# Gate rows made between the low parts of probabilities on GpSimd, in an attention and expert block

## What was changed

The five gate operations move behind `zv_low` in GpSimd's list, one behind each of its five low parts of probabilities. The operations, their operands and the semaphores stay as they are.

```diff
-            gate, sign, size = gate_rows[:, :], gate_sign[:, :], gate_size[:, :]
-            pool.wait_ge(act_took, act_takes.index("mods2") + 1)
-            pool.tensor_scalar(sign, gate, 0.0, 2.0, ALU.is_ge, ALU.mult).then_inc(gate_steps, 1)
...
-            pool.wait_ge(gate_steps, 4)
-            pool.tensor_tensor(gate, size, sign, ALU.mult).then_inc(gate_steps, 1)
 
             pool.wait_ge(zv_high_ok, 1)
             pool.tensor_tensor(zv_low[:, :, :], z_aug[:, :, :], zv_high[:, :, :].bitcast(F32), ALU.subtract
                                ).then_inc(zv_low_ok, 1)
 
-            for s in POOL_LOW:
+            gate, sign, size = gate_rows[:, :], gate_sign[:, :], gate_size[:, :]
+
+            def gate_step(n):
+
+                if n == 0:
+                    pool.wait_ge(act_took, act_takes.index("mods2") + 1)
+                    ins = pool.tensor_scalar(sign, gate, 0.0, 2.0, ALU.is_ge, ALU.mult)
+                else:
+                    pool.wait_ge(gate_steps, n)
+                if n == 1:
+                    ins = pool.tensor_scalar(sign, sign, -1.0, None, ALU.add)
+                elif n == 2:
+                    ins = pool.tensor_tensor(size, gate, sign, ALU.mult)
+                elif n == 3:
+                    ins = pool.tensor_scalar(size, size, TOP, None, ALU.max)
+                elif n == 4:
+                    ins = pool.tensor_tensor(gate, size, sign, ALU.mult)
+                ins.then_inc(gate_steps, 1)
+
+            for n, s in enumerate(POOL_LOW):
                 low_part(pool, "pool", s)
+                gate_step(n)
             pool.wait_ge(x_in[0], 16)
             pool.tensor_copy(y[:, :, :], x[:, 0:QT, :]).then_inc(y_ok, 1)
```

## The computation

```python
mod = (_silu(c) @ wmod).reshape(1, 6, 1, -1)
sa, ca, ga, sb, cb, gb = (mod[:, i] for i in range(6))
ga = (2 * (ga >= 0) - 1) * jnp.maximum(jnp.abs(ga), 0.25)     # the gates
gb = (2 * (gb >= 0) - 1) * jnp.maximum(jnp.abs(gb), 0.25)
h = _layernorm(x) * (1 + ca) + sa
x = x + ga * attention(h, W_qkv, W_out)          # 16 heads of 64, 2048 tokens, float32
h = _layernorm(x) * (1 + cb) + sb
x = x + gb * experts(h, Wg, W1, W2, W3)          # 8 experts, top 2, silu(h W1) * (h W2), W3
```

## Where the time went without the edit

| What | Value |
|---|---|
| time, median of 3 runs | 291.37 us (291.23 to 291.99) |
| profiled execution: time, and span of its slowest core | 291.74 us, 290.2 us |
| TensorE, VectorE, ScalarE, GpSimd busy, share of the span | 92%, 72%, 61%, 30% |
| the chain that ended last: TensorE, VectorE, issue, ScalarE | 83%, 5%, 4%, 3% |
| TensorE busy from 75 to 280 us | 203.43 of 205 us |
| the five gate operations on GpSimd, in order | 1.10, 0.87, 0.74, 0.85, 0.73 us |
| GpSimd's waits ahead of its low parts of steps 2 to 5 | 2.68, 4.49, 2.26, 2.31 us |
| GpSimd's product of gate and output weights, two halves | 61.56 to 66.51 us |
| granted TensorE clock of the cores, mean over the span | 0.993 to 0.994; cores 2 and 6 1.000 |
| spans of cores 2 and 6, and of the other six | 288.0 and 287.5, 288.8 to 290.2 us |

### Profiler output for the unedited kernel

The page is one execution under the profiler, slowest core; times in us unless marked ns, Lnnn a source line. Parts: engine busy times, 40 slices in busy tenths (PEclk is TensorE's granted clock), DMA queues, the critical chain, the costliest instruction groups (busy, mean ns, idle before and its releaser), DMA issues.

```text
span 290.2 us, 5083 instructions; the slowest of 8 cores (287.5 to 290.2 us)
## 1 busy us (share of the span) xinstructions
PE 268.3 (92%) x1427; PEld 227.7 (78%) x1427; DVE 210.4 (72%) x384; ACT 177.7 (61%) x226; POOL 87.3 (30%) x113
## 2 busy tenths in 40 slices
PE   1297969999999999999999999999999999998986
PEld 1184758998878888888888888888888889996766
DVE  2589775668687758777888898889878653576871
ACT  4476725555756666656666656676566768665661
POOL 5059963481000000000000399999600000000210
PEclk9999979999999999999999999999999999999999
DMA  5940000000000000000009300000000000000000
GB/s 67 338 85 1 2 0 0 2 1 2 0 0 3 1 2 1 0 2 0 0 1 303 134 0 3 0 0 2 1 0 2 1 0 2 0 3 0 0 5 19
DMA packets 3587, 7.16 MB, mean 25 GB/s; under 512 B 588, under 2 KB 1896, under 8 KB 3176
## 3 DMA queue, kind: packets, MB, share of 16 engines
q1 hardware_dynamic: 3560, 6.84, 8.8%
HBM read 6.69 MB, written 0.13 MB: 24 GB/s over the span
## 4 chain that ended last, share of the span: by engine, by line
PE 83%; DVE 5%; issue 4%; ACT 3%; DMA 2%; SPq 0%; POOL 0%; DVEq 0%; ACTq 0%; POOLq 0%
PE psum L1153 10%; PE psum L1288 10%; PE psum L1289 10%; PE psum L1287 10%; PE psum L1319 10%; PE psum L1320 10%; PE psum L1329 10%; DMA x<-x_dram 2%; PE psum L1227 2%; PE psum L1084 2%; DVE max_parts L818 1%; PE psum L1215 1%; PE psum L1072 1%; PE psum L1078 1%; PE psum L1404 1%
## 5 line engine op out<-in xcount | busy, mean ns | idle before, releaser
L818 DVE TENSOR_REDUCE max_parts<-psum 128x1 f32<-128x512 f32 x128 | 86.9, 690 | 35.0 <-PE psum L1153 32.2
L644 ACT ACTIVATE probs<-psum 128x1024 f32<-128x1024 f32 x63 | 64.7, 1027 | 66.4 <-PE psum L1289 66.4
L356 DVE TENSOR_TENSOR p_low<-probs,p_high 128x1024 fp32r<-128x1024 f32 x58 | 76.5, 1318 | 10.3 <-ACT p_high L649 9.5
L649 ACT CAST p_high<-probs 128x1024 fp32r<-128x1024 f32 x63 | 66.2, 1051 | 8.8
L1287 PE MATMUL psum<-q_high,zt_high 128*128 128x512 f32 (+1 forms) x160 | 59.9, 374 | 0.0
L1289 PE MATMUL psum<-q_high,zt_low 128*128 128x512 f32 (+1 forms) x160 | 55.9, 349 | 0.0
L1288 PE MATMUL psum<-q_low,zt_high 128*128 128x512 f32 (+1 forms) x160 | 55.9, 349 | 0.0
L1153 PE MATMUL psum<-zt_high,q_high 128*128 128x512 f32 x128 | 51.2, 404 | 3.3 <-DVE max_parts L818 3.1
L1319 PE MATMUL psum<-p_high,zv_high 128*128 128x512 f32 (+1 forms) x160 | 54.1, 350 | 0.0
L1320 PE MATMUL psum<-p_high,zv_low 128*128 128x512 f32 (+1 forms) x160 | 54.0, 350 | 0.0
L1329 PE MATMUL psum<-p_low,zv_high 128*128 128x512 f32 (+1 forms) x160 | 40.4, 350 | 0.0
(11 more groups left out here) (146 smaller groups left out, 287.4 us busy)
## 6 DMA issues: line engine op xcount, KB each, us to landing
w<-w_dram SPq DMA_DIRECT2D x3, 1024.0 KB, 10.0
x<-x_dram SPq DMA_DIRECT2D x4, 256.0 KB, 7.2
wk<-wk_dram SPq DMA_DIRECT2D x2, 256.0 KB, 7.5
wq_t<-wq_t_dram SPq DMA_DIRECT2D x2, 256.0 KB, 8.2
wv<-wv_dram SPq DMA_DIRECT2D x1, 512.0 KB, 9.6
wout_pairs<-wout_dram SPq DMA_DIRECT2D x2, 256.0 KB, 9.5
wmod<-wmod_dram SPq DMA_DIRECT2D x1, 256.0 KB, 7.7
wmod<-wmod_dram SPq DMA_DIRECT2D x1, 128.0 KB, 2.5
```

The costliest lines, as they stand in the source:

```text
L356: engine.tensor_tensor(p_low[:, s % SLOTS, :], probs[:, s % 2, :], p_high[:, s % SLOTS, :].bitcast(F32), ALU.subtract).then_inc(low_ok[by], 1)
L644: act.activation(probs[:, s % 2, :], psum[:, SCORE + 2 * (s % 2):SCORE + 2 * (s % 2) + 2, :] .rearrange("p a n -> p (a n)"), ACT.Exp, scal ...
L649: act.copy(p_high[:, s % SLOTS, :], probs[:, s % 2, :]).then_inc(high_ok, 1)
L818: dve.tensor_reduce(max_parts[:, g % 2, n:n + 1], aux_bank(work), AX_X, ALU.max).then_inc(aux_taken, 1)
```

## Measured

Change in run time: -1.0%.

The changed kernel takes 288.66 us (288.54 to 288.97, 4 runs), beside 291.68 us of the kernel before in the same comparison: a ratio of 0.9899, with a 95% interval of 0.9881 to 0.9918. That is 3.0 us faster. The profiled execution of after took 288.64 us, with a span of 287.1 us on its slowest core, core 0.

The account below looks back on a forecast made before the run. The prediction took the kernel as bound by TensorE behind its first steps, but not where the change acts. Its terms, 2.4 + 1.6 - 0.6 = 3.4 us, led from 291.4 to 288.0 us, range 286.8 to 289.6 us.

Parts of the forecast that it names:

- The two subtractions don't run side by side: GpSimd's tokens' low part and VectorE's first low part of probabilities: moving the former earlier takes 2.4 us off the path.
- The clock stays up: TensorE's clock, 0.72 in the mean from 37 to 43 us, stays up after the change: 1.6 us more.
- 13 products at 0.09 us and three at 0.2 us: At full clock, some 13 256-column products take 0.12 instead of 0.21 us, three 512-column ones 0.2 us less each: 1.6 us.
- The gate steps fit into GpSimd's waits: Gate steps of 0.7 to 1.1 us fit waits of 2.3 to 4.5 us between low parts; their 4.3 us cost nothing there.
- The later product with the output weights: Pushed 0.75 us later by the fifth gate step, it stretches VectorE's next low part; the sum takes off 0.6 us.
- What is won ahead of the stage that TensorE bounds is kept to the end: All 3.4 us stand ahead of the stage that TensorE bounds, so they are kept to the end.
- The 203.4 of 205 us: TensorE's busy time in what the prediction called the last 205 us, its sign that TensorE bounds the kernel there.
- The sum of 3.4 us: Whole kernel: 2.4 + 1.6 - 0.6 = 3.4 us, from 291.4 to 288.0 us.
- The way to a slower kernel: Another GpSimd subtraction meets VectorE's operation, stall and low clock stay, low parts lengthen about 1.2 us: 292.6 us; slower 0.03.

Follow-up runs that it names:

- the second comparison: Four kernels, each the changed one with a single edit, run on one chip beside the kernel before, which took 295.27 us there.

## Afterwards

### Why the prediction was nearly right: the stall, the clock and what was given back

The main cause of the 3.0 us (291.68 to 288.66 us) is that GpSimd's 4.6 us subtraction for the tokens' low part no longer lies across VectorE's first low part of probabilities. The gate steps mattered only by standing ahead of it. VectorE's operation fell from 3.95 to 1.21 us, and TensorE's idle time of 2.43 us behind it vanished. It is shown by putting an unused subtraction of the same size into the old place: with it VectorE's operation took 4.06 us, TensorE waited 2.54 us, and the kernel was 0.2% slower than before the change (ratio 1.0023). Three fills in the same place, longer but reading nothing, left VectorE at 1.22 us and the kernel at 292.15 us, a ratio of 0.9884. (These kernels and those named below ran beside the kernel before at 295.27 us; the changed kernel's own ratio is 0.9899.)

Point by point:

- The two subtractions don't run side by side, and moving one frees 2.4 us of TensorE. Right: on the two cores whose clock hadn't fallen, the stretch from the first score product to the products with the key weights, which holds the stall, went from 14.12 and 14.15 to 11.51 us, 2.6 us. The 2.4 us were the idle time that the profile shows behind the end of the product before; the next one would have begun 0.16 us ahead of that end, so the wait was worth 2.6 us.
- The clock stays up and gives 1.6 us more. Right for the cores that set the time: before, the eight cores took 14.12 to 15.66 us for that stretch, so the low clock cost 1.4 to 1.5 us on three, 0.8 to 0.9 us on three and nothing on two. After, the clock was 1.00 there and all took 11.49 to 11.51 us. The size was that of the worst cores, which set the time of the slowest core. The terms of the prediction, 13 products at 0.09 us and three at 0.2 us, add up to 1.8 and not to its 1.6 us; the runs gave 1.5 us.
- The gate steps fit into GpSimd's waits. Right: 0.81 to 2.55 us of each wait behind a gate step are left, and with all five steps moved behind the last low part the kernel took 291.91 us, a ratio of 0.9875 beside 0.9899, so no slower than with one step in each gap.
- The later product with the output weights gives 0.6 us back, by stretching VectorE's next low part. Right: that low part went from 1.98 to 2.67 us, TensorE's wait behind it from 0.16 to 0.86 us, so 0.7 us. With the product's second half held back behind that low part, the low part took 1.22 us and the kernel 291.08 us. That is 1.07 us less than with the fills, where the low part takes 2.67 us as in the changed kernel: the later place costs 0.7 us, and the whole stretching, which was there in part before, 1.1 us.
- What is won ahead of the stage that TensorE bounds is kept to the end. Right: in the 205 us that end 7.1 us before the end of the span TensorE was busy for 202.66 us before the change and for 202.67 us after it. The 203.4 of 205 us, which the prediction called the last, are those from 75 to 280 us; in the 10.2 us behind them TensorE was busy for 6.9 us. The sum doesn't rest on that.
- The sum of 3.4 us was a little large for the time; the measured gain is 3.0 us. From the first score product to the end, the slowest core of each profile gained just 3.4 us (290.2 - 28.49 = 261.7 us, 287.1 - 28.80 = 258.3 us): 4.2 us for stall and clock (2.6 and 1.5 us), less 0.8 us given back, beside the 2.4, 1.6 and 0.6 us of the forecast. That the sum is met so closely is luck: the errors of the terms cancel. But the slowest core of after began its scores 0.3 us later. The sum left out that cores begin at different times (27.2 to 28.5 us before, 26.8 to 28.8 us after), while the time is that of whichever ends last. Why the start varies wasn't tried.
- The way to a slower kernel was that another subtraction of GpSimd would meet the same operation of VectorE. It didn't happen: GpSimd's own low part of step 1 begins at 35.63 us, when VectorE's has ended at 35.33 us.

### What to carry to other kernels

Where VectorE subtracts two on-chip operands on the path, look at what GpSimd reads at that moment: a long operation there costs VectorE nearly its whole remainder (2.7 us here, with 2.9 us of GpSimd's operation left), and delays all that is queued behind. Order GpSimd's list so that its longest reading operation runs while VectorE reduces from PSUM (all 128 reductions of maxima took 0.67 to 0.69 us in the changed kernel, those beside the tokens' low part too); small work that nobody needs soon goes behind it. Then look where the moved work comes to lie, since it can meet the next operation of the same kind, and price a short idle time of TensorE with the low clock that can follow it.

### What the runs showed of the hardware

Where both engines subtract tiles of on-chip memory, whichever begins first keeps the other waiting to the end of its instruction. The profile shows that wait as a longer instruction and not as idle time. The timeline of the changed kernel shows both orders in the later splitting of weights:

```profile
185.20 1.22 DVE L356 TENSOR_TENSOR p_low<-probs,p_high 128x1024 fp32r<-128x1024 f32 x1
185.31 1.71 POOL L503 TENSOR_TENSOR w_low<-w,w_high 128x256 fp32r<-128x256 f32 x1
...
188.35 0.74 POOL L503 TENSOR_TENSOR w_low<-w,w_high 128x256 fp32r<-128x256 f32 x1
188.37 1.80 DVE L356 TENSOR_TENSOR p_low<-probs,p_high 128x1024 fp32r<-128x1024 f32 x1
```

At 185 us VectorE is first and keeps its 1.22 us, while GpSimd's 0.74 us become 1.71 us. At 188 us GpSimd is first by 0.02 us, and VectorE ends 1.08 us behind GpSimd's end, nearly its whole own length. The first low part before the change was such a case too: GpSimd's low part of step 1, queued behind, took 3.35 us instead of 2.40 us, since VectorE had its turn in between. The Trainium skill, "SBUF — State Buffer", section "Who interferes with whom", states that a VectorE instruction with two SBUF inputs contends with a GpSimd instruction that reads SBUF, but not with one that only writes it. The runs agree: 4.06 us beside the subtraction, 1.22 us beside the fills.

The granted clock doesn't always fall behind the same idle time. Before the change, TensorE's wait of 2.4 us stood on all eight cores; in the 10 us from 35 us on, the clock's mean was 0.83 on six of them and 1.00 on cores 2 and 6. With the unused subtraction the wait was 2.53 to 2.57 us on all eight, and the clock 0.83 on cores 1, 2, 5 and 7 and 1.00 on the others. So neither the core nor the length of the wait decided it. Where the clock fell it went to 0.50, the lower of TensorE's two levels (1.2 GHz): before the change on core 0 from 38 us on, as TensorE started again, on core 7 from 40 us on, and from 44 us on it was 1.00 again on every core. What a core loses by it was 0.8 to 1.5 us.

The clock was also lower where TensorE hadn't been idle. In the four profiles of the second comparison it stood at 0.81 for stretches of 5 us and more between 150 and 200 us, on core 0 as on core 4, while TensorE was busy for 75.00 of the 75 us from 150 us on. What lowers it there wasn't tried.
